# Down projections of three groups as seven block products, with weight blocks and sums in five slots

## The diff under test

In groups 0 to 2 the down product is split into blocks: x2 into even and odd feature tiles and into the first and last 512 rows, the weights into the same two feature sets (B1x, B2x) and two blocks of 512 columns. A pass F (two per group) covers two blocks of columns 1024 apart and all 1024 rows by seven products of blocks, in the order 1, 2, 6, 5, 7, 4, 3, each for four pairs of row blocks r, of 8 matmuls each. The blocks B11, B21, B12, B22 are converted by VectorE and their sums T1 to T4 are formed by it, in five slots of 8 KB; it also forms three sums of x2 by unit in the up stage (`s_x2s`) and one in place. Two PSUM banks for each r collect partial sums; ScalarE copies four of the seven states, VectorE adds three. The eight output buffers `s_cp` lie where the up stage keeps `s_su3`, `s_t`, `s_u2` and `s_u3`. There are still 32 stores for each group. The bias is added to `zd` by 16 DMAs in each of the up stages of groups 1 and 2. The last group's down stage keeps its form; four of its eight weight halves are converted in its up stage. The order of `dnq` and `adn` in HBM follows.

```diff
+    s_po = [at(f"s_po{k}", [128, 8, 512], BF16, D0 + 8192 * k if k < 4 else A0) for k in range(5)]
+    s_x2s = at("s_x2s", [128, 3, 8, 512], BF16, C0)
+    s_cp = [at(f"s_cp{k}", [128, 512], F32, L0 + 6144 + 2048 * k) for k in range(8)]
-    s_cp = at("s_cp", [128, 4, 512], F32, A0)
...
+        P_DM = (1, 2, 6, 5, 7, 4, 3)
+        A_DM = (1, 6, 7, 4)
+        V_DM = (2, 7, 3)
+        PO = ("B11", "B21", "B12", "T1", "B22", "T2", "T4", "T3")
+        DB, DG = OB[0:4], OB[4:8]
+        def cp_slot(s, r):
+            return {6: (5, 6, 7, 2)}.get(s, (0, 1, 3, 4))[r]
...
+            def store(F, r, s, sem, count):
+                i, nh = {2: (r, 0), 7: (r + 4, 1), 4: (r + 4, 0), 3: (r, 1)}[s]
+                q = 1024 * nh + 512 * (F % 2)
+                k = cp_slot(6 if s == 3 else s, r)
...
+                e.wait_ge(sem, count)
+                e.dma_start(zd[i, :, q:q + 512], s_cp[k][:, :], accum_op=ALU.add).then_inc(d_ba[k], 16)
...
+                for F in (2 * g, 2 * g + 1):
+                    for r in range(4):
+                        store(F, r, 2, v_dm, vd(F, 2, r))
+                    for r in range(4):
+                        store(F, r, 7, v_dm, vd(F, 7, r))
...
+                    for r in range(4):
+                        store(F, r, 4, a_dm, ad(F, 4, r))
+                    for r in range(4):
+                        store(F, r, 3, v_dm, vd(F, 3, r))
...
+            def down_product(F, s, r, c0=0, c1=8):
+                bank = (DB if s in (1, 6, 7, 4) else DG)[r]
+                kind = {1: "B11", 2: "B21", 6: "T2", 5: "T1", 7: "T3", 4: "T4", 3: "B22"}[s]
...
+                    e.wait_ge(v_po, po(F, kind))
+                    if s == 1:
+                        if F % 2 == 0:
+                            after_stage(24 + 8 * g, bank)
+                        else:
+                            e.wait_ge(a_dm, ad(F - 1, 4, r))
...
+                for c in range(c0, c1):
...
+                    mm = e.matmul(pb[bank][:, :], down_lhs(s, c, r), po_slot(F, kind)[:, c, :],
+                                  start=(c == 0 and s in (1, 2, 5)), stop=(c == 7),
+                                  skip_group_check=(s not in (1, 2, 5)))
...
@@ chain_read
+                    if N > 24 and n < 2:
+                        e.wait_ge(d_ba[3 + n], 16 * 3 * 2 * (N // 8 - 3))
...
@@ scalar_prog, behind each up stage
+                if g < LAST:
+                    for F in (2 * g, 2 * g + 1):
+                        for s in A_DM:
+                            for r in range(4):
+                                k = cp_slot(s, r)
+                                e.wait_ge(p_dm, pd(F, s, r))
+                                if cp_uses(F, s) > 0:
+                                    e.wait_ge(d_ba[k], 16 * cp_uses(F, s))
...
+                                e.activation(s_cp[k][:, :], pb[DB[r]][:, :], AF.Copy).then_inc(a_dm, 1)
...
@@ sums_a
+                if N > 25 and N % 8 == 1:
+                    for k in range(3):
+                        e.wait_ge(d_ba[k], 16 * (2 if k == 2 else 6) * (N // 8 - 3))
...
+            def make(F, kind):
+                dst = po_slot(F, kind)[:, :, :]
+                if kind in RAW:
...
+                        e.wait_ge(p_dm, pd(F - 1, (6, 5, 7, 3)[k], 3))
+                        e.wait_ge(v_po, po(F - 1, "T3"))
+                    sd = s_sdl[1] if F == 0 else s_sdl[c]
+                    e.scalar_tensor_tensor(dst, raw_buffer(F, kind), 7.5,
+                                           sd[:, 0:1, :].to_broadcast([128, 8, 512]),
+                                           ALU.subtract, ALU.mult).then_inc(v_po, 1)
...
+                elif kind == "T2":
+                    e.wait_ge(p_dm, pd(F, 1, 3))
+                    e.wait_ge(v_po, po(F, "B22"))
+                    e.tensor_sub(dst, po_slot(F, "B22")[:, :, :], po_slot(F, "T1")[:, :, :]).then_inc(v_po, 1)
...
+            def down_add(F, s, r):
...
+                k = cp_slot(6 if s == 3 else s, r)
+                e.tensor_add(s_cp[k][:, :], pb[DG[r]][:, :], s_cp[k][:, :]).then_inc(v_dm, 1)
...
@@ vector_prog
             for g in range(NGRP):
                 B = 24 + 8 * g
+                if g > 0:
+                    sums_a(B + 1)
...
+                            if g == LAST and n < 4:
+                                deq_dn(n)
+                        if g < LAST and n > 0:
+                            x2_sums(g, n - 1)
...
+                for F in (2 * g, 2 * g + 1):
+                    make(F, "T2")
+                    if F % 2 == 0:
+                        low_rank_acc(g)
+                    for r in range(4):
+                        down_add(F, 2, r)
+                    make(F, "T4")
+                    make(F, "T3")
+                    if F % 2 == 0:
+                        x2_sum3(g)
+                    deq_up(16 * g + 16 + 2 * (F % 2))
+                    deq_up(16 * g + 17 + 2 * (F % 2))
+                    if F % 2 == 0:
+                        sums_a(B + 8)
+                    else:
+                        sums_b(B + 8)
+                    if F < 5:
+                        make(F + 1, "B11")
+                        make(F + 1, "B21")
+                    for r in range(4):
+                        down_add(F, 7, r)
+                    if F < 5:
+                        make(F + 1, "B12")
+                        make(F + 1, "T1")
+                    for r in range(4):
+                        down_add(F, 3, r)
+                    if F < 5:
+                        make(F + 1, "B22")
```

More of the change, by code:

```diff
@@ L108, in build_program @@
     s_su = at("s_su", [128, 2, 128], F32, L0 + 24576)
+    s_q8f = at("s_q8f", [128, 8, 512], I8, A0 + 36864)
+    s_q8w = [at(f"s_q8w{k}", [128, 2, 8, 512], I8, WUP[k]) for k in range(3)]
+    s_sdl = [at("s_sdl0", [128, 1, 512], F32, C0 + 29696), at("s_sdl1", [128, 1, 512], F32, L0 + 22528)]
     s_q8d = at("s_q8d", [128, 2, 8, 512], I8, C0)
     s_sd = at("s_sd", [128, 2, 512], F32, C0 + 8192)
-    s_t2a = at("s_t2a", [128, TO], F32, C0 + 12288)
-    s_adn = at("s_adn", [128, 64, 32], BF16, C0 + 16384)
     s_bdnl = at("s_bdnl", [128, D], BF16, C0 + 20480)
+    s_t2a = at("s_t2a", [128, TO], F32, A0 + 36864)
     s_t2 = at("s_t2", [128, TO], BF16, C0 + 24576)
@@ L205, in up_order, with pd, ad, vd @@
             return sorted(keys, key=lambda k: keys[k])
+        P_DM = (1, 2, 6, 5, 7, 4, 3)
[3 more added lines that the diff above has]
+        DB, DG = OB[0:4], OB[4:8]
+        def pd(F, s, r):
+            return 28 * F + 4 * P_DM.index(s) + r + 1
+        def ad(F, s, r):
+            return 16 * F + 4 * A_DM.index(s) + r + 1
+        def vd(F, s, r):
+            return 12 * F + 4 * V_DM.index(s) + r + 1
+        def po(F, kind):
+            return 8 * F + PO.index(kind) + 1
+        def po_slot(F, kind):
+            if kind in ("B21", "T4"):
+                return s_po[1 + 2 * (F % 2)]
+            if kind == "T1":
+                return s_po[3 - 2 * (F % 2)]
+            return s_po[{"B11": 0, "T2": 0, "B12": 2, "T3": 2, "B22": 4}[kind]]
+        def cp_slot(s, r):
+            return {6: (5, 6, 7, 2)}.get(s, (0, 1, 3, 4))[r]
+        def cp_uses(F, s):
+            return F if s == 6 else 3 * F + (1, 7, 4).index(s)
+        RAW = ("B11", "B21", "B12", "B22")
+        def raw_buffer(F, kind):
+            k = RAW.index(kind)
+            return s_q8f[:, :, :] if F == 0 else s_q8w[(8 * ((F - 1) // 2 + 1) + 2) % 3][:, k % 2, :, :]
+        def raw_sem(F, kind):
+            k = RAW.index(kind)
+            return (0, 16 * (k + 1)) if F == 0 else (k % 2, 16 * ((4 if k % 2 == 0 else 0) + 2 * (F - 1) + k // 2 + 1))
         UNITS = [0, 2, 1, 3] + list(range(4, 64))
@@ L260, in gpsimd_prog @@
             e.wait_ge(p_o, 32)
-            e.wait_ge(d_x1t[NT - 1], 16)
+            e.wait_ge(d_tr[NT - 1], 32)
             e.dma_start(s_bupl[:, :, :], bupl[0, :, :, :]).then_inc(d_bupl, 16)
-            e.wait_ge(pc_12, 27)
-            e.dma_start(s_adn[:, :, :], adn[:, :, :]).then_inc(d_adn, 16)
-            e.wait_ge(pc_12, 29)
-            e.dma_start(s_bdnl[:, :], bdnl[:, :]).then_inc(d_bdnl, 16)
[L267 to L279, removed]
+            e.wait_ge(v_dt, 1)
@@ new lines, in gpsimd_prog @@
+            for g in range(LAST):
+                if g > 0:
+                    for k in range(8):
+                        e.wait_ge(d_ba[k], 16 * (2 * g if k in (5, 6, 7, 2) else 6 * g))
+                    for n in range(8):
+                        e.wait_ge(pc_12, 24 + 8 * g + n + 1)
+                        for q in range(2):
+                            q0 = 1024 * (g - 1) + 512 * q
+                            e.dma_start(zd[n, :, q0:q0 + 512], bd[0:1, q0:q0 + 512].to_broadcast([128, 512]),
+                                        accum_op=ALU.add).then_inc(d_bd, 16)
+                    e.wait_ge(d_bd, 16 * 16 * g)
+                for F in (2 * g, 2 * g + 1):
[3 more added lines that the diff above has]
```

(171 more changed lines are left out.)

218 lines of the change are left out of this document (114 added, 104 removed).

## The computation

```python
x  = layernorm(x + attention(x))
w_up = ((up_q - 7.5) * repeat(up_scale, 64)).T          # 2048 x 8192
x2 = relu(x @ w_up + b_up + x @ up_a @ up_b)
w_dn = ((dn_q - 7.5) * repeat(dn_scale, 64)).T          # 8192 x 2048
y  = layernorm(x + x2 @ w_dn + b_dn + x2 @ dn_a @ dn_b)
```

## Where the time went without the edit

| what | value |
|---|---|
| median of 3 runs | 1537.47 us (1536.94 to 1538.28) |
| the profiled execution | 1536.54 us, span of the slowest core 1535.0 us |
| TensorE products, busy | 1491.6 us, 97% of the span |
| VectorE, busy | 845.7 us, 55% |
| ScalarE, busy | 309.9 us, 20% |
| chain that ended last | TensorE 84%, VectorE 6%, DMA 4% |
| granted TensorE clock | 0.995 to 0.998 of full speed |
| 978 to 1090 us (down stage of group 1) | VectorE busy 42.22 us of 112, DMA engines 0.76 |
| 1090 to 1198 us (up stage of group 2) | VectorE busy 65.58 us of 108, DMA engines 0.20 |

### Its profile

One profiled execution on the slowest core, in us unless ns is written; L12 is line 12 of the kernel. 1 busy time (PEld: TensorE's weight loads), 2 busy tenths in 40 slices (PEclk: granted clock), 3 DMA queues, 4 the chain that ended last, 5 costly groups with the idle time before them and its releaser, 6 DMA issues.

```text
span 1535.0 us, 19846 instructions; the slowest of 8 cores (1528.0 to 1535.0 us)
## 1 busy us (share of the span) xinstructions
PE 1491.6 (97%) x6951; PEld 668.9 (44%) x7056; DVE 845.7 (55%) x993; ACT 309.9 (20%) x489; POOL 115.1 (7%) x161
## 2 busy tenths in 40 slices
PE   6999999999999999989999999999999999999997
PEld 2444444444444444434444444444444444444443
DVE  0687543344444267879565388253294622583844
ACT  4101211221222211223300033211233211232011
POOL 1100000000000000000022200122100222000000
PEclk9999999999999999999999999999999999999999
DMA  9985649332469185434199621388421686331522
GB/s 174 167 142 84 109 83 163 71 59 65 90 111 157 28 272 163 124 95 131 21 183 141 84 84 55 52 152 124 59 81 35 124 157 78 90 86 76 192 110 83
DMA packets 88816, 167.17 MB, mean 109 GB/s; under 512 B 39696, under 2 KB 47888, under 8 KB 80400
## 3 DMA queue, kind: packets, MB, share of 16 engines
q0 software_dynamic: 22608, 76.69, 33.2%
q1 hardware_dynamic: 65536, 88.15, 19.4%
q10 hardware_dynamic: 576, 1.05, 0.3%
HBM read 167.04 MB, written 41.94 MB: 136 GB/s over the span
## 4 chain that ended last, share of the span: by engine, by line
PE 84%; DVE 6%; DMA 4%; issue 3%; ACT 2%; DVEq 0%; SPq 0%; ACTq 0%; POOLq 0%
PE pb L529 39%; PE pb L683 27%; PE pb L394 7%; PE pb L608 5%; PE pb L591 4%; DVE s_wu L1068 2%; DMA s_pt<-s_p 1%; DVE s_wd L1084 1%; DMA s_xf<-xq 1%; ACT s_p L784 1%; PE pb L546 1%; DMA s_su<-ups 1%; DMA s_wq<-wq 1%; PE pb L661 0%; DVE s_z L1127 0%
## 5 line engine op out<-in xcount | busy, mean ns | idle before, releaser
L683 PE MATMUL pb<-s_wd,s_x 128*128 128x512 bf16 x2000 | 446.8, 379 | 4.1 <-DVE s_wd L1084 1.1
L683 PEld LDWEIGHTS pb<-s_wd,s_x 128*128 128x128 bf16 x2048 | 199.4, 98 | 243.5 <-issue 5.1
L1084 DVE SCALAR_TENSOR_TENSOR s_wd<-s_q8d,s_sd 128x4096 bf16<-128x4096 int8 x32 | 140.9, 4418 | 75.2 <-PE pb L683 75.2
L529 PE MATMUL pb<-s_x1t,s_wu 128*128 128x512 f16 x768 | 177.5, 379 | 0.0
L1068 DVE SCALAR_TENSOR_TENSOR s_wu<-s_q8u,s_su 128x2048 bf16<-128x2048 int8 x64 | 143.9, 2284 | 15.0 <-DMA s_su<-ups 15.0
L529 PE MATMUL pb<-s_tf,s_su 128*128 128x512 f16 x512 | 122.4, 385 | 11.0 <-ACT s_t L748 7.1
L529 PEld LDWEIGHTS pb<-s_x1t,s_wu 128*128 128x128 bf16 x768 | 72.8, 98 | 90.4 <-issue 6.3
L608 PE MATMUL pb<-s_wo,s_ct 128*128 128x512 bf16 x502 | 110.6, 379 | 0.5
L394 PE MATMUL pb<-s_xq,s_wq 128*128 128x512 bf16 x470 | 103.2, 379 | 2.1 <-DMA s_wq<-wq 1.6
L278 POOL DMA_DIRECT2D zd<-s_cp x96 | 82.1, 868 | 245.2 <-ACT s_cp L840 163.3
L529 PEld LDWEIGHTS pb<-s_tf,s_su 128*128 128x128 bf16 x512 | 49.7, 99 | 76.0 <-issue 20.0
(11 more groups left out here) (153 smaller groups left out, 1417.0 us busy)
## 6 DMA issues: line engine op xcount, KB each, us to landing
zd<-s_cp POOLq DMA_DIRECT2D x96, 256.0 KB, 5.7
s_q8u<-upq SPq DMA_DIRECT2D x64, 256.0 KB, 2.8
s_q8d<-dnq SPq DMA_DIRECT2D x32, 512.0 KB, 5.3
s_w<-wk POOLq DMA_DIRECT2D x8, 1024.0 KB, 18.3
s_w<-xk POOLq DMA_DIRECT2D x8, 1024.0 KB, 19.7
s_w<-wv POOLq DMA_DIRECT2D x8, 1024.0 KB, 8.4
s_z<-xr SPq DMA_DIRECT2D x8, 1024.0 KB, 16.5
s_wo<-wo POOLq DMA_DIRECT2D x8, 1024.0 KB, 17.6
```

Source lines behind the costliest of these rows:

```text
L529: mm = e.matmul(out, lhs(N, s, c), rhs(N, s, c), start=(c == 0 and s in (1, 5, 2)), stop=(c == 7), skip_group_check=(s not in (1, 5, 2)))
L683: mm = e.matmul(pb[bank][:, :], s_x2[:, c, i * 128:i * 128 + 128], s_w[:, db % 2, c, :], start=(c == 0), stop=(c == 15 and g < LAST))
L1084: e.scalar_tensor_tensor(s_w[:, db % 2, 8 * hf:8 * hf + 8, :], s_q8d[:, n % 2, :, :], 7.5, s_sd[:, s % 2:s % 2 + 1, :].to_broadcast([128, ...
```

## Expected

The prediction took TensorE to bound the stages that change. From 1537.5 us it took 41.4 us of saved products, added 21 us of group-end stalls and 2 us in the last up stage: 1519 us, range 1502 to 1538.

## Measured

The kernel now needs 1.8% more time.

The changed kernel takes 1564.35 us (median of four runs, 1561.64 to 1571.35) against 1537.2 us before: a ratio of 1.018, 95% interval 1.016 to 1.0199. It is slower by 27 us (1.8%); 1519 us was forecast, with a range up to 1538.

What follows compares the result with a forecast made beforehand.

Steps and rivals of the forecast that it cites:

- the price of the group ends: End of groups 0 to 2: next up stage's sums wait for the last stores, 5 to 9 us three times, about 21 us.
- The saving: Down stages of three groups: 448 products in place of 512 each, at 0.216 us, saving 41.4 us, all on the path.
- VectorE's time in a pass: Seven-product pass of 48.4 us: VectorE's work takes 43 to 48 us and just fits, about 5 us slack before T2.
- The place of the stall: Group ends: last store lands 12 to 16 us after the last product; next stage wants its sums some 7 us in.
- Each landing 5.7 us after issue: Group ends: stores issued behind the last additions, eight in a row, each land 5.7 us after issue.
- Some 2 us: Last up stage, which now converts four blocks: some 2 us more.
- The counter-case: Stores and loads crowd DMA queues: six passes each 4 us over, group ends stall 10 us, about 1552 us; slower 0.15.

## Review

### Why the prediction was wrong

The forecast was 1519 us: 41.4 us of TensorE saved, 21 us given back in three stalls at the ends of groups, 2 us in the last up stage. Measured were 1564.35 us. The main cause is that nothing may touch an output buffer until its store has landed: with the stores reading bytes that nobody writes, the same products, additions and stores took 1513.45 us. The waits for landing cost 51 us, more than the products saved. The step that failed is the price of the group ends, "a stall of 5 to 9 us, three times, about 21 us": 51 us stand in its place. Two smaller terms missed as well: the first up stage, which is not in the sum, cost 10.7 us more, and the last one 6 in place of 2.

- **The saving was right.** It was 192 products less at 0.216 us. With the landing waits gone a down stage takes 89.6 us where 104.6 less 74 products (16.0 us) gives 88.6, and with group 0's sums of x2 also left out and the last group's conversions two units later the kernel took 1498.9 us, 3 us above 1537.2 - 41.4.
- **VectorE's time in a pass was right.** "That just fits": the blocks took 4.41 us, the sums 2.28, the additions 0.68, and once the landing waits were gone each of the three changed down stages ran without a wait of more than 0.8 us for VectorE.
- **The place of the stall was right, its price failed.** The forecast had the last store land 12 to 16 us after the last product; on the slowest core it had landed 21.4, 16.4 and 15.0 us after, by the start of the sums that waited for it. TensorE stood 29.3 us for the sums, up to 10.2 each, so the stall itself was 8 us dearer than the 21. The rest was left out of the forecast: 12.6 us of waits for ScalarE's copies out of PSUM, and the slow products behind the longer waits. By the comparison of stages, with and without waits for landing, the three group ends cost the slowest core 18.3, 11.8 and 10.1 us, and the down stages 12.9 more, 53 us in all. Three things made that up:
  - "Each landing 5.7 us after issue" was the median of stores issued mostly one at a time, 32 over a stage of 104 us. The changed kernel issues them in bursts of up to eight, and they landed after 10.2 us. With half the bytes in each store and every wait in place, the landing was 5.8 us, the waits for the sums 6.8 us in place of 29.3 and the time 1517 us.
  - A late landing delays the next store. In a pass, the product named 7 and the product named 4, which follows it, leave through the same four buffers. At the end of group 1 ScalarE stood idle for 13.27 us until a store of product 7 had landed, and so the store of that copy and the seven behind it left later. This chain was left out; between the two passes of a group it also held TensorE, by 8.6 us in all on the slowest core.
  - Behind such a stall the granted clock was 0.50 of full speed: the eight products behind a wait of 10.24 us took 3.57 us, where eight take 1.89. With this, waits of 41.9 us in the trace stand beside 53 us of longer stages.
- **The metric is the slowest core.** The median landing was 9.0 to 10.2 us by core, and each core stood differently long: on one core (core 4) the three group ends cost 34 us and the down stages nothing, on the slowest (core 0) both together 53. The cores came in between 1540.5 and 1562.8 us; without waits for landing between 1505.1 and 1511.1. The forecast worked out one core.
- **The up stages were not summed.** VectorE's sums of x2 were not put beside the four block conversions that also stand in the first up stage. Without the landing waits that stage took 126.5 us against 113.6 + 2.2, 10.7 us more, and leaving out group 0's sums gave 7 back. The other 3.8 were a wait of 2.1 us behind a block conversion and the slow products after it, by the trace. "Some 2 us" for the last up stage was 6: 116.8 against 110.7, and 110.1 once the four conversions stood two units later.
- With these terms the sum is 1537.2 - 41.4 + 51 + 10.7 + 6 = 1563.5, against 1564.35 measured. The 51 is itself the difference of two measured times, so what closes is the rest: 1512.5 against the 1513.45 us without waits for landing.

The counter-case named in the forecast (1552 us: group ends of 10 us, and passes that run over by crowded DMA queues) had the right size of one stall, but not its reason. The passes ran over by 12.9 us in all on core 0 and not at all on core 4, against 24 forecast, and where nothing waited for a landing they did not run over, though the queues carried the same bytes; nor did VectorE, in the changed kernel, wait for the load of any block it converted. That its time lay near the measured one is in part luck. The chances gave slower 0.15.

### What to carry to other kernels

A buffer that is free "when its store has landed" is on the critical path as soon as the next user is the engine that bounds the kernel; read the landing time for the spacing at which the new order issues the stores, not the median of the old order. Before two stages share bytes, write down which store of the first is last and which instruction of the second needs those bytes first: here the next stage needed them 7 us after its start, and the last store landed 15 to 21 us after it. A saving on the bounding engine must be followed through the stages around it: here part of the work that pays for it went to VectorE in a stage where four block conversions already made others wait for it.

### What the hardware showed

Accumulating stores of 256 KB landed in 5.7 us (median) when spread over a stage, in 10.2 us in bursts of up to eight, in 12.8 us in such bursts when no copy waited for them, and in 5.8 us at 128 KB in bursts. The Trainium skill, page "DMA: Bandwidth & Descriptors", section "Anatomy of one DMA — SWDGE (gpsimd) path", gives about 2.0 us and the bytes over 436 GB/s for a transfer that GpSimd issues, which would be an estimate of 2.6 us for such a store; these accumulating stores took two to five times that, and the measurement decides.

TensorE's rows on core 0 at the end of group 0 show what a stall does to the clock:

```profile
875.02 3.75 PE L624 MATMUL pb<-s_x1t,s_wu 128*128 128x512 f16 x16
881.85 2.69 PE L624 MATMUL pb<-s_tf,s_su 128*128 128x512 f16 x8 [3.08 <-ACT s_cp L1015]
884.34 2.81 PE L624 MATMUL pb<-s_x1t,s_wu 128*128 128x512 f16 x8
897.39 3.57 PE L624 MATMUL pb<-s_tf,s_su 128*128 128x512 f16 x8 [10.24 <-DVE s_su L1078]
900.76 1.49 PE L624 MATMUL pb<-s_x1t,s_wu 128*128 128x512 f16 x3
```

The eight products from 897.39 to 900.76 start 0.42 us apart, half the usual rate, at a granted clock of 0.50: the lower of the two levels, 1.2 GHz. The Trainium skill, page "TensorE: Matmul & The Clock Gate", section "Wait — 56ns, not 53.3ns?", gives 426.7 ns from start to start for 512 columns at that level and 215.7 at 2.4 GHz; the trace agrees, with 421 and 216.
